# Last 16 windows of edge sums: second half takes in the first half, gathered rows added on VectorE

**Profiler page.** The page is one execution under the profiler, slowest core; times in us unless marked ns, Lnnn a source line. Parts: engine busy times, 40 slices in busy tenths (PEclk is TensorE's granted clock), DMA queues, the critical chain, the costliest instruction groups (busy, mean ns, idle before and its releaser), DMA issues. The chain is left out here.

```text
span 4334.6 us, 49149 instructions
## 1 busy us (share of the span) xinstructions
PE 2640.0 (61%) x12881; PEld 1887.0 (44%) x12910; DVE 2584.6 (60%) x6099; ACT 1834.7 (42%) x3642; POOL 2827.4 (65%) x2506
## 2 busy tenths in 40 slices
PE   5879776799999994444699960048300025454691
PEld 3556576644444443333698640025200024444461
DVE  5766540033333337888788787789348982355891
ACT  3542100045555557989533136643135663322241
POOL 7667745455555556730477588777788877775376
PEclk8889887899999995555799985579755556666896
DMA  9995496743333327989899689974479961232351
GB/s 366 397 391 123 59 222 149 173 155 137 136 136 136 136 107 294 349 332 349 317 407 392 157 207 355 353 271 115 72 158 297 362 252 53 77 105 83 105 173 57
DMA packets 489134, 922.78 MB, mean 213 GB/s; under 512 B 88471, under 2 KB 272170, under 8 KB 488890
## 3 DMA queue, kind: packets, MB, share of 16 engines
q1 hardware_dynamic: 305922, 701.96, 44.9%
q0 software_dynamic: 155232, 164.95, 17.6%
q10 hardware_dynamic: 27736, 53.12, 3.2%
HBM read 547.43 MB, written 374.83 MB: 213 GB/s over the span
## 5 line engine op out<-in xcount | busy, mean ns | idle before, releaser
L613 POOL DMA_INDIRECT h<-l_rows,l_oi x196 | 320.8, 1636 | 233.1 <-DMA h<-l_rows,l_oi 164.4
L1774 PE MATMUL conv_psum<-conv_room,l_rows 128*128 128x256 f32 (+3 forms) x784 | 238.2, 448 | 364.3 <-DVE conv_room L1813 322.1
L1666 POOL DMA_INDIRECT l_rows<-x1n,far_end x196 | 221.7, 1131 | 270.4 <-POOLq L262 210.9
L1758 POOL DMA_INDIRECT u<-l_rows,sort_own x196 | 321.8, 1642 | 92.0 <-issue 54.8
L1758 POOL DMA_INDIRECT x<-l_rows,sort_own x196 | 340.8, 1739 | 62.7 <-issue 60.9
L1318 ACT ACTIVATE mlp_act<-mlp_p_z,t,a 128x512 f32<-128x512 f32 x392 | 283.3, 773 | 230.9 <-PE mlp_p_z L1358 230.9
L1358 PE MATMUL mlp_p_z<-mlp_hT,W1T 128*128 128x512 f32 x784 | 370.4, 595 | 1.6 <-DVE mlp_hT L1270 1.6
L1367 PE MATMUL mlp_p_z<-mlp_act,W2T 128*128 128x512 f32 x784 | 368.8, 593 | 0.0
L1597 PE MATMUL out_p_r<-ident,out_rb 128*128 128x128 f32 x784 | 192.7, 427 | 265.4 <-ACT out_rb L1576 265.4
L1895 ACT ACTIVATE conv_chunk_room<-conv_chunk_room 128x1024 f32<-128x1024 f32 x196 | 206.8, 1056 | 329.0 <-DVE conv_chunk_room L1935 226.0
L1774 PEld LDWEIGHTS conv_psum<-conv_room,l_rows 128*128 128x128 f32 x784 | 144.3, 195 | 454.1 <-issue 362.5
(11 more groups left out here) (352 smaller groups left out, 7464.5 us busy)
## 6 DMA issues: line engine op xcount, KB each, us to landing
h<-l_xb ACTq DMA_DIRECT2D x98, 512.0 KB
l_xb<-h SPq DMA_DIRECT2D x98, 512.0 KB, 6.9
mlp_hb<-h SPq DMA_DIRECT2D x98, 512.0 KB, 3.3
z_t<-mlp_z POOLq DMA_DIRECT2D x98, 512.0 KB, 2.9
out_zb<-z_t SPq DMA_DIRECT2D x98, 512.0 KB, 6.3
x1n<-out_y SPq DMA_DIRECT2D x98, 512.0 KB, 4.7
base_qb<-x1n SPq DMA_DIRECT2D x98, 512.0 KB, 7.0
u<-base_ub SPq DMA_DIRECT2D x98, 512.0 KB, 6.0
```

Of the source, the lines that this page charges most:

```text
L613: pool.indirect_dma_start(table, bass.IndirectOffsetOnAxis(ap=oi[:, e:e + 1], axis=0), column(w, c), None, compute_op=ALU.add).then_inc(ad ...
L1666: pool.indirect_dma_start(rows[:, e, :], None, table, bass.IndirectOffsetOnAxis(ap=g["far_end"][:, 1, e:e + 1], axis=0)).then_inc(arrived[ ...
L1758: pool.indirect_dma_start(self.table, at, self.rows[:, e, :], None, compute_op=ALU.add).then_inc(self.added[c], 16)
L1774: last = nc.tensor.matmul(self.p_T[s][:, n * P:self.SPAN], rows[:, w * self.CW + n, :], self.same[s][:, self.BLOCK[n]:self.BLOCK[n + 1]], ...
```

**Starting point.**

| what | value |
|---|---|
| median of three runs | 4335.7 us |
| profiled execution, its own time / its span | 4336.34 / 4334.6 us |
| first / last scatter of the first layer starts | 167.6 / 838.1 us |
| 196 scatters, busy on GpSimd | 320.8 us |
| idle before them, put down to scatters' DMA | 164.4 us |
| TensorE busy, granted clock, 700 to 760 us | 48.37 of 60 us, 0.72 |
| DMA share, 560 to 600 / 640 to 700 / 700 to 760 / 760 to 820 us | 1.19 / 0.66 / 0.69 / 0.77 |

**Task.**

```python
msg = relu(x[src] + edge_attr @ We.T + be)
agg = segment_sum(msg, dst, num_segments=N)
h   = (1.0 + eps) * x + agg            # then two batch norms and products, and three more layers
```

**Change tried.** With `WHOLE_FROM = WINDOWS - RING = 12`, windows 12 to 27 compare the first half's four columns also with the second half's keys (`across`), so that the second half's sums hold the first half's. Counts of equal keys are added up, so that an edge of the first half whose key comes again in the second goes to a spare row. The second half's scatter no longer waits for the first half's. In all windows VectorE adds the gathered rows to the message in PSUM, and writes the sum to the ring, where TensorE added them by an identity product; relu then works in place in the ring. Sums, comparisons and copies move one group later in the loops.

```diff
+    WHOLE_FROM = WINDOWS - RING
...
+        across = sc.sb("across", [P, 4, LATER])
...
                 pool.wait_ge(sums_ready, 2 * w + k + 1)
-                wait(pool, added, 16 * (w * WIN + c0))
+                if k == 0 or w < WHOLE_FROM:
+                    wait(pool, added, 16 * (w * WIN + c0))
...
-                wait(pe, msg_ready, t - 1)
+                wait(pe, msg_added, t - 1)
...
-                nc.tensor.matmul(p_msg[s], attrT[s][:, :], g["WeT"][:, :], start=False, stop=False,
-                                 skip_group_check=True)
-                pe.wait_ge(arrived[t % WIN], 32 * (t // WIN + 1))
-                nc.tensor.matmul(p_msg[s], ident[:, :], pair(t), start=False, stop=True,
+                nc.tensor.matmul(p_msg[s], attrT[s][:, :], g["WeT"][:, :], start=False, stop=True,
                                  skip_group_check=True).then_inc(msg_psum, 1)
...
+                    whole = k == 1 and w >= WHOLE_FROM
                     for c in range(c1 - c0):
+                        if whole:
+                            for n in range(c0):
+                                nc.tensor.matmul(p_sums[k][:, c * D:(c + 1) * D], across[:, n, c * P:(c + 1) * P],
+                                                 column(w, n), start=(n == 0), stop=False)
...
-                nc.scalar.activation(pair(t), p_msg[t % 2], ACT.Relu).then_inc(msg_ready, 1)
+                nc.scalar.activation(pair(t), pair(t), ACT.Relu).then_inc(msg_ready, 1)
...
-                    act.wait_ge(summed, 2 * w + k + 1)
+                    act.wait_ge(summed, 2 * w + (2 if w >= WHOLE_FROM else k + 1))
...
+                    if k == 1 and w >= WHOLE_FROM:
+                        for n in range(c0):
+                            e = w * WIN + n
+                            last = nc.vector.scalar_tensor_tensor(
+                                out=across[:, n, :], in0=key_row[w % 2][:, c0 * P:c1 * P], scalar=keys[:, e:e + 1],
+                                in1=upper[:, P:P + LATER], op0=ALU.is_equal, op1=ALU.mult,
+                                accum_out=count_across[w % 2][:, n:n + 1])
...
+            def add_rows(t):
+                dve.wait_ge(msg_psum, t + 1)
+                dve.wait_ge(arrived[t % WIN], 32 * (t // WIN + 1))
+                nc.vector.tensor_tensor(pair(t), p_msg[t % 2], pair(t), ALU.add).then_inc(msg_added, 1)
```

More of the change, by code:

```diff
@@ L366, in first_sum_and_norm @@
         upper = sc.sb("upper", [P, HALF_SPAN])
+        LATER = WIN * P - HALF_SPAN
+        across = sc.sb("across", [P, 4, LATER])
+        count_across = [sc.sb(f"count_across{s}", [P, 4]) for s in two]
+        assert LATER + P <= HALF_SPAN
         gate = sc.sb("gate", [1, WINDOWS + 1])
@@ L420, in first_sum_and_norm @@
         low_ready, touch_ready, needed_ready = (sc.sem(n) for n in ("low_ready", "touch_ready", "needed_ready"))
[L421 to L424, removed]
+        attr_turned, attrT_ready, msg_psum, msg_added, msg_ready = (
+            sc.sem(n) for n in ("attr_turned", "attrT_ready", "msg_psum", "msg_added", "msg_ready"))
+        hot_ready, hot_used, deg_ready, sq_ready, eps_ready, need_ready, counted = (
+            sc.sem(n) for n in ("hot_ready", "hot_used", "deg_ready", "sq_ready", "eps_ready", "need_ready", "counted"))
         raw_zero, raw_in, sort_step, turned, turned_back, decoded, lists_out, lists_in = (
@@ L702, in window_sums @@
                             last = nc.tensor.matmul(p_sums[k][:, c * D:(c + 1) * D], same[k][:, a:a + P],
-                                                    column(w, c0 + n), start=(n == 0), stop=(n == c))
+                                                    column(w, c0 + n), start=(n == 0 and not whole), stop=(n == c))
                     last.then_inc(summed, 1)
@@ L746, in _ @@
             turn(0)
-            for t in range(GROUPS + 2):
+            for t in range(GROUPS + 3):
                 if t < GROUPS:
@@ L753, in _ @@
                     turn_sort(t)
-                if t % WIN == 5 and t < GROUPS:
+                if t % WIN == 6 and t < GROUPS:
                     window_sums(t // WIN * 2)
-                if t % WIN == 1 and t >= WIN:
+                if t % WIN == 2 and t >= WIN:
                     window_sums(t // WIN * 2 - 1)
@@ L802, in message @@
             def message(t):
-                act.wait_ge(msg_psum, t + 1)
-                nc.scalar.activation(pair(t), p_msg[t % 2], ACT.Relu).then_inc(msg_ready, 1)
+                act.wait_ge(msg_added, t + 1)
+                nc.scalar.activation(pair(t), pair(t), ACT.Relu).then_inc(msg_ready, 1)
             def take_sums(w):
@@ L809, in take_sums @@
                     a = (w * WIN + c0) % (RING * WIN)
-                    act.wait_ge(summed, 2 * w + k + 1)
+                    act.wait_ge(summed, 2 * w + (2 if w >= WHOLE_FROM else k + 1))
                     nc.scalar.copy(flat(rows[:, a:a + c1 - c0, :]), p_sums[k][:, 0:(c1 - c0) * D]).then_inc(sums_ready, 1)
             act.wait_ge(scale_ready, 1)
-            for t in range(GROUPS + 4):
+            for t in range(GROUPS + 5):
                 for m in fills(t):
@@ L818, in _ @@
                     evacuate(t)
-                if 0 < t <= GROUPS:
-                    message(t - 1)
+                if 2 <= t < GROUPS + 2:
+                    message(t - 2)
                 if t == 5:
@@ L829, in _ @@
                                       ).then_inc(raw_in, 16)
-                if t % WIN == 0 and t >= WIN and t <= GROUPS:
+                if t % WIN == 1 and WIN < t <= GROUPS + 1:
                     take_sums(t // WIN * 2 - 2)
-                if t % WIN == 3 and t > WIN:
+                if t % WIN == 4 and t > WIN:
                     take_sums(t // WIN * 2 - 1)
@@ L1141, in compare_keys @@
                             op0=ALU.is_equal, op1=ALU.mult, accum_out=count[w % 2][:, c0 + n:c0 + n + 1])
+                    if k == 1 and w >= WHOLE_FROM:
[5 more added lines that the diff above has]
+                                accum_out=count_across[w % 2][:, n:n + 1])
                     last.then_inc(same_ready, 1)
                 dve.wait_ge(same_ready, 2 * w + 2)
+                if w >= WHOLE_FROM:
+                    nc.vector.tensor_tensor(count[w % 2][:, 0:4], count[w % 2][:, 0:4], count_across[w % 2][:, :], ALU.add
+                                            ).then_inc(counted, 1)
+                    dve.wait_ge(counted, w - WHOLE_FROM + 1)
                 nc.vector.scalar_tensor_tensor(
@@ L1150, in compare_keys @@
                                         ).then_inc(oi_ready, 1)
[L1152 to L1159, removed]
+            def add_rows(t):
+                dve.wait_ge(msg_psum, t + 1)
+                dve.wait_ge(arrived[t % WIN], 32 * (t // WIN + 1))
+                nc.vector.tensor_tensor(pair(t), p_msg[t % 2], pair(t), ALU.add).then_inc(msg_added, 1)
+            for t in range(GROUPS + 1):
+                if t < GROUPS:
+                    for e in (2 * t, 2 * t + 1):
+                        h = e % 2
+                        wait(dve, hot_used, e - 1)
+                        nc.vector.tensor_scalar(hot_lo[h][:, :], columns[:, 0:P], lo_digit[:, e:e + 1], None, ALU.is_equal)
+                        nc.vector.tensor_scalar(hot_hi[h][:, :], columns[:, :], hi_digit[:, e:e + 1], None, ALU.is_equal
+                                                ).then_inc(hot_ready, 1)
+                if t:
+                    add_rows(t - 1)
+                if t % WIN == 4:
                     compare_keys(t // WIN * 2)
-                if t % WIN == 6:
-                    compare_keys(t // WIN * 2 + 1)
-                sort_on(t)
+                if t % WIN == 0 and t:
+                    compare_keys(t // WIN * 2 - 1)
+                if t < GROUPS:
+                    sort_on(t)
             dve.wait_ge(hot_used, EC)
```

**After the run.** About level: a run takes 0.39% less time than it did.

The changed kernel takes 4319.98 us, the median of six runs (4319.4 to 4323.51), against 4336.31 us of the kernel before (six runs, 4332.47 to 4346.1): a ratio of 0.9961, 95% interval 0.995 to 0.9972. It is 16 us faster, where 60 us were forecast. The profiled execution has a span of 4320.4 us, against 4334.6 us.

What follows compares the result with a forecast made beforehand. GpSimd's scatters of windows 13 to 27 were taken to set the pace and the stage's end; 4 us less a window over 15 windows gives 60 us, nothing counted elsewhere: 4276 us, range 4252 to 4303 us.

Steps and rivals of the forecast that it cites:

- The direction: Whole kernel: faster by over 0.2% has a chance of 0.93, within 0.2% 0.04, slower 0.03.
- both have room, so I count nothing there: TensorE and VectorE: 3.0 us added against 2.5 us saved, an add a group, four comparisons a window; no time counted.
- this floor: TensorE's 98 chunks of h, 207 us, 2.1 us each; almost 7 chunks take 14.8 us, just under a 16.8 us window.
- all later stages stay as they are: Stages behind the end of the scatters: expected to stay unchanged, so the gain is kept.
- The range: Whole kernel: 4252 to 4303 us around the predicted 4276 us.
- The strongest way to the other side: VectorE waits for gathered rows, delaying one-hot products: 0.8 us on each of 98 groups, about 4350 us; slower 0.03.

**Why the prediction was wrong.**

The prediction said that the scatters of the last 15 windows set the pace, that a window would fall from 20.8 to 16.8 us without its middle wait, 60 us in all, and that the gain would reach the end. The sum of the first part came true: the last scatter starts at 779.4 us instead of 838.1 us, 58.7 us earlier. Its parts did not, so that some luck is in it. The first five of these windows, of which the prediction expected the least, take 15.7 us each instead of 23.8 us and bring 40 us; the next nine take 19.2 us instead of 20.6 us and bring 12 us. The early ones ran without the loads of `h` beside them (the DMA engines' share is 0.32 from 562 to 600 us, and was 1.19 from 560 to 600 us before), because the pass that reads them began late. Still, with this pass begun 42 us earlier, in the kernel without the products with `across`, the last scatter came at 779.2 us all the same. The direction was right too. But the kernel is only 16 us faster (4319.98 against 4336.31 us), for two reasons.

**The main cause: the message loop ends 61 us later, and the moments pass behind it then sets the end.** The failed step was "both have room, so I count nothing there". The terms in it were nearly right (24 passes with `across`, 3.0 us a window, against 2.5 us saved), but the sum of the busy times is not the time of the loop. TensorE was 90% busy before (175.4 of the 196 us from 330 us on), and it and VectorE hand work to each other in a fixed order. Two windows in the middle of the loop took 28 us before and 42 us after. Of these 14 us, TensorE's waits make 5.2 us (42.00 − 34.91 against 28.00 − 26.11). Its work at full clock makes about 3 us, by an estimate from rows at that clock: seven groups of 2.46 us and two sums of 3.73 us before, 24.7 us, against seven of 2.02 us and two of 6.7 us (56 passes at 0.12 us) after, 27.5 us. The other 6 us are the lower clock: the busy time exceeds that work by 7.4 us after and by 1.4 us before.

The wait comes from the order on VectorE. It makes a window's comparisons in one burst, now of eleven instead of seven, and only then the one-hot rows that TensorE wants next; TensorE stands still up to 5.2 us, where the longest such wait was 1.6 us in this part before. Behind such a wait TensorE runs at 1.2 GHz for some microseconds: a product took 1.22 us instead of 0.70 us, and the granted clock from 330 us to the end of the loop was 0.79, against 0.89 before. The Trainium skill, "TensorE: Matmul & The Clock Gate", section "HAM oscillation — how this bites in real kernels", tells of a loop that waits for DMA at each turn and starts the next one cold; the trace agrees (1.22 us instead of 0.70 us behind the wait of 5.15 us), with a wait for VectorE in the DMA's place.

Runs settled it. With the whole windows alone, and TensorE's identity product kept, the last relu starts at 586.7 us, as with the whole change (586.4 us); with the adds on VectorE alone it starts at 519.1 us, 6 us earlier than before. So the whole windows delay the loop, not the adds. The adds bring the loop nothing either: they take the identity product off TensorE, but with the adds alone TensorE waits 16.0 us for one-hot rows instead of 9.0 us and the granted clock is 0.82 instead of 0.89, and with the whole windows the clock is 0.79 with the adds and 0.87 without. The kernel with the whole windows alone took 4299.9 us (40 us less than the kernel before on that chip, ratio 0.9892), 20 us less than the one with both: its moments end 4 us earlier, its output stage, told of below, takes 439.0 us instead of 450.2 us, and the rest is open. Without the products with `across` the last relu starts at 548.7 us: the products account for 38 of the 61 us. With all products kept and the comparisons only spread over neighbouring groups it starts at 550.6 us and the clock is 0.91: 36 us are in the burst. With 54 useless products put into the waits, some 23 us of work (seven took 3.00 us), it starts at 567.1 us, 19 us earlier, at a clock of 0.90; behind the long waits the clock still fell, so more than that may hang on it. These shares overlap and don't add up, since work, waits and clock feed each other.

The late loop costs the gain because the pass over `h` for the second moments stands behind it on TensorE and is itself some 200 us of work (201.6 us busy from 616 to 829 us). The prediction had named this floor, but laid it against the length of a window only (14.8 us of work in 16.8 us) and left the start of the pass where it was, at 544 us. It also took the floor from rows at the lower clock: the pass's products took 207.4 us before, at a granted clock of 0.80, and 183.4 us after, at 0.93. After, the moments wait 13 us for the first chunk and then run from 616.4 to 827.4 us with only 7 us of waits; the scatters, the last issued at 779.4 us, no longer set the end. The stage ends 32 us earlier instead of 59 us. With the loop ending earlier, at 548.7 us (without the products with `across`) or 550.6 us (comparisons spread), the moments ended at 803.6 and 805.8 us.

**The second cause: the layer's output stage takes 12 us longer, 450.2 against 438.2 us.** The failed step was "all later stages stay as they are". Their code does, but its place does not. At four turns of that stage's loop VectorE stands still for 5.5 to 6 us, waiting for no other engine; after the change it stands still once more, 2.4 to 3.0 us, four times, 11.3 us in all. With 64 idle memsets ahead of that code and nothing else changed the second standstill is gone, the stage takes 438.5 us, and the kernel takes 4311.9 us at a ratio of 0.9932 instead of 0.9961. The Trainium skill, "Runtime: NRT & Kernel Launch", section "Instruction fetch mechanics", says that instructions come in blocks and that a taken branch to one that isn't there stalls the engine while it is fetched. The trace agrees: an 8 KB transfer of instructions starts inside each of the twelve standstills (four before, eight after), and queue q14 has 40 such transfers in this stage after, against 36 before and 36 with the memsets. The queue isn't marked with its engine, so that it is VectorE's is inferred, and why the code's place costs one transfer more at each of these turns stays open.

A further 6 us are lost behind the output stage (20.0 us ahead at its end, 14.2 us at the end of the kernel, in the two profiles). From the end of that stage to the end of the kernel it is 2242.3 us before and 2248.1 us after, and between 2239.7 and 2248.7 us in the profiles of the other kernels, so that 6 us may be chance; that was not tried and stays open.

The range was too narrow on its upper side: it held errors in the wait that goes, and none in the start of the pass behind it. The strongest way to the other side named VectorE's order holding up TensorE's one-hot products, which is the right place, but let VectorE wait for gathered rows, where the comparisons held it; it put 0.8 us on each of 98 groups, 78 us, and 61 us came.

**What to carry to other kernels.**

Where a change takes a wait from one engine and pays with work on others, price that work in the loop where it lands, as the period of the loop (work, hand-over waits and the clock behind them), and follow what starts only when that loop ends. Two engines of which one is 90% busy and the other 60% (TensorE and VectorE from 330 us to the loop's end before) have no room if they take turns; cutting the other's burst into pieces gave back 36 of 61 us here without removing any work. And a difference in a stage that the diff doesn't touch may be the place of its loop's code: look for waits put down to "issue" at the loop's turns, and count the instruction transfers there, before explaining it by data.

**What the runs showed of the hardware.**

- Filling TensorE's waits with useless products made the loop 19 us shorter, though they are some 23 us of work: the granted clock rose from 0.79 to 0.90. Seven products (3.00 us) and a wait of 2.0 us did not keep the clock from falling, two products (0.98 us) and a wait of 0.7 to 0.8 us did.
- VectorE's standstill at a turn of a long loop is 5.5 to 6.2 us, and the code's place decides on a second one of 2.4 to 3.0 us and on how many turns have the first (four before, three with the memsets). An 8 KB instruction transfer starts inside each of those of the kernels before and after, and the stage has 40 such transfers with the second standstills, 36 before and with the memsets.
- A landing wait behind seven scatters took 4.3 to 6.6 us from 614 us on, beside loads of `h` of 512 KB each (DMA share 1.11 from 616 to 800 us), and 2.3 to 2.4 us between 564 and 596 us (share 0.32). Before, beside such loads, it took 4.0 to 6.5 us behind four scatters and 2.4 to 2.6 us behind three, from 640 us on.
